# Gated attention on eight cores: the first own diagonal block moves from the end of the kernel into its first group

## The diff under test

The four tiles of diagonal block 0 are put into the first group, right behind the two tiles of block 0 in that group. Their score copies for transposing go to a view `s_early` of the buffer `weight`, which is in use only later. The last stage has 12 tiles instead of 16, and the steps at which the four normalisations run are now listed. The last two of eight column sums of x, that TensorE took at steps 4 and 7, and ScalarE's copy of them, stand ahead of the flag.

```diff
+EARLY = (0,)
...
+            if g == 0 and blk in EARLY:
+                for t in range(TPB):
+                    add("direct", blk * TPB + t, blk, t, True, t == 0, t == TPB - 1)
+                accs.append(blk)
...
     for i in range(QB):
+        if i in EARLY:
+            continue
         for t in range(TPB):
             add("direct", i * TPB + t, i, t, True, t == 0, t == TPB - 1)
...
-    OWN0 = TILES - QB * TPB
-    OWN_ACC0 = len(accs) - QB
+    LATE = [i for i in range(QB) if i not in EARLY]
+    OWN0 = TILES - len(LATE) * TPB
+    accs_of = [[n for n, blk in enumerate(accs) if blk == b] for b in range(QB)]
...
+        s_early = weight[:, QB * BLK // 2:QB * BLK // 2 + TPB * BLK].rearrange("p (t n) -> p t n", t=TPB)
...
+        WHOLE = [2, 5, 7, 7]
+        GATHERED = [3, 6, 8, 8]
+        OWNED = [3, 6, 8, 9]
+        SPREAD = [4, 7, 9, 9]
+        NORMALISED = [4, 7, 10]
...
+        def mirrored(tile):
+
+            return s_early if tile.blk in EARLY else s_mem[:, LATE.index(tile.blk) % 2]
...
             nc.scalar.mul(nb2[:], b2c[:], -1.0).then_inc(par_done, 1)
+            row_of_x()
             low(1)
...
-                if tile.blk == 0 and tile.t == 0:
+                if tile.blk == LATE[0] and tile.t == 0:
                     act.wait_ge(fold_low, FOLDS)
...
-                    if tile.o == PER_GROUP // 2 - 1:
-                        row_of_x()
...
                 after = k - LAG - OWN0
-                if after >= TPB - 1 and after % TPB == TPB - 1 and after // TPB < QB - 1:
-                    whole_sums(after // TPB)
-                if after == QB * TPB - 5:
-                    whole_sums(QB - 1)
+                for i in range(QB):
+                    if after == WHOLE[i]:
+                        whole_sums(i)
...
-                if after >= TPB and after % TPB == 0 and after // TPB <= QB - 1:
-                    own_sums(after // TPB - 1)
-                if after == QB * TPB - 3:
-                    own_sums(QB - 1)
-                if after > TPB and after % TPB == 2 and after // TPB <= QB - 1:
-                    normalise_context(after // TPB - 1)
+                for i in range(QB):
+                    if after == OWNED[i]:
+                        own_sums(i)
+                for i in range(QB - 1):
+                    if after == NORMALISED[i]:
+                        normalise_context(i)
...
-            for i in range(NB - 2):
+            for i in range(NB - 1):
                 sums_x(i)
             turned_low(0)
+            sums_x(NB - 1).then_inc(xs_ps, 1)
             pe.wait_ge(vmin_done, 1)
...
             for k in range(GROUP, TILES + LAG):
-                if k == 2 * GROUP:
-                    sums_x(NB - 2)
-                if k == 3 * GROUP + 1:
-                    sums_x(NB - 1).then_inc(xs_ps, 1)
                 if k < TILES:
                     scores(tiles[k])
...
-                if after >= TPB and after % TPB == 0 and k < TILES:
-                    gather_sums(after // TPB - 1)
-                if after >= TPB and after % TPB == 2 and k < TILES:
-                    spread_sums(after // TPB - 1)
+                for i in range(QB - 2):
+                    if after == GATHERED[i]:
+                        gather_sums(i)
+                    if after == SPREAD[i]:
+                        spread_sums(i)
```

More of the change, by code:

```diff
@@ L140, in attention_gate_kernel @@
     GROUPS = OTHERS // PER_GROUP
-    OWN0 = TILES - QB * TPB
-    OWN_ACC0 = len(accs) - QB
+    LATE = [i for i in range(QB) if i not in EARLY]
+    OWN0 = TILES - len(LATE) * TPB
+    accs_of = [[n for n, blk in enumerate(accs) if blk == b] for b in range(QB)]
+    copied = [0]
+    for tile in tiles:
+        diagonal = tile.kind == "direct" and tile.pair is None
+        copied.append(copied[-1] + bool(tile.kept or (diagonal and tile.t < TPB - 1)))
     PAIR0 = others[-1].k + 1
@@ L443, in copies_by @@
         def copies_by(tile):
-            return len(keeping) + tile.blk * (TPB - 1) + min(tile.t + 1, TPB - 1)
+            return copied[tile.k + 1]
+        def mirrored(tile):
+            return s_early if tile.blk in EARLY else s_mem[:, LATE.index(tile.blk) % 2]
         def cols(blk):
@@ L684, in keep_scores @@
                 act.wait_ge(sub_done, tile.v + 1)
-                if tile.blk == 0 and tile.t == 0:
+                if tile.blk == LATE[0] and tile.t == 0:
                     act.wait_ge(fold_low, FOLDS)
-                if tile.blk == 1 and tile.t == 0:
+                if tile.blk == LATE[1] and tile.t == 0:
                     for t in range(TPB):
@@ L691, in keep_scores @@
                     later = slice((tile.t + 1) * P, BLK)
-                    nc.scalar.copy(s_mem[:, tile.blk % 2, tile.t, later], ps[:, tile.bank, later]).then_inc(copy_done, 1)
+                    nc.scalar.copy(mirrored(tile)[:, tile.t, later], ps[:, tile.bank, later]).then_inc(copy_done, 1)
             def fold_exps(tile):
@@ L896, in add_context @@
                 to = cacc[:, :, cols(tile.blk)]
-                if n < QB:
+                if n == accs_of[tile.blk][0]:
                     nc.vector.tensor_copy(to, ps[:, bank:bank + CH, :]).then_inc(acc_done, 1)
@@ L959, in normalise_context @@
                     dve.wait_ge(zb_done, i + 1)
-                    dve.wait_ge(acc_done, OWN_ACC0 + i + 1)
+                    dve.wait_ge(acc_done, accs_of[i][-1] + 1)
                     by = ps[:, side_bank(i), :]
@@ L963, in normalise_context @@
                     dve.wait_ge(zw_done, 1)
-                    dve.wait_ge(acc_done, OWN_ACC0)
+                    dve.wait_ge(acc_done, accs_of[i][-2] + 1)
                     by = z_wide
@@ L1011, in _ @@
                     add_weight(others[w - W_LAG])
-                if w % PER_GROUP == 0 and 1 <= w // PER_GROUP <= GROUPS:
+                if w >= 0 and w % PER_GROUP == 0 and 1 <= w // PER_GROUP <= GROUPS:
                     row_sums(w // PER_GROUP - 1)
@@ L1090, in free_bank @@
                 if before.kept:
-                    pe.wait_ge(copy_done, keeping[before.k] + 1)
+                    pe.wait_ge(copy_done, copies_by(before))
                 if before.pair is not None:
                     pe.wait_ge(fold_exp, folded(before) + 1)
-                elif before.kind == "direct":
+                elif before.kind == "direct" and before.t < TPB - 1:
                     pe.wait_ge(copy_done, copies_by(before))
@@ L1123, in scores @@
                     kept = [keep[:, unit, :] for _, unit in tile.taken]
-                    copies = sum(1 for at in keeping if at < tile.k - tile.o % PER_GROUP)
+                    copies = copied[tile.k - tile.o % PER_GROUP]
                 else:
-                    kept = [s_mem[:, tile.blk % 2, u, :] for u in range(tile.t if tile.pair is None else 0)]
-                    copies = copies_by(tile) - (tile.t < TPB - 1)
+                    kept = [mirrored(tile)[:, u, :] for u in range(tile.t if tile.pair is None else 0)]
+                    copies = copied[tile.k]
                 new = len(kept) * P
@@ L1293, in _ @@
                     other_sums(k - OWN0 - TPB, 1)
[L1294 to L1300, removed]
+                for i in range(QB - 2, QB):
+                    if after == GATHERED[i]:
+                        gather_sums(i)
+                for i in range(QB - 2, QB):
+                    if after == SPREAD[i]:
+                        spread_sums(i)
             pe.wait_ge(pin_done, 1)
```

## The program it belongs to

```python
# x: (4, 256, 64, 64) float32, so C = 256, N = H * W = 4096
mu, var = mean(x, axis=1), var(x, axis=1)
x_flat = ((x - mu) * rsqrt(var + EPS)).reshape(B, C, N)
correlation = einsum('bcn,bcm->bnm', x_flat, x_flat)      # symmetric
attn = softmax(correlation, axis=-1)
context = einsum('bcm,bnm->bcn', x_flat, attn)
s = mean(context + x, axis=(2, 3))
cw = sigmoid(relu(s @ w1.T + b1) @ w2.T + b2)
out = x + gamma * (context * cw[:, :, None, None])
```

## Baseline

| | |
|---|---|
| time, median of 3 runs | 423.77 us (423.53 to 426.18) |
| span of the profiled execution, slowest core | 421.6 us |
| spans of the eight cores | 416.8 to 421.6 us |
| TensorE (PE) busy | 391.8 us, 93% |
| VectorE (DVE) busy | 345.6 us, 82% |
| ScalarE (ACT) busy | 275.5 us, 65% |
| GpSimd (POOL) busy | 115.6 us, 27% |
| chain that ended last | PE 68%, DVE 12%, issue 7% |
| 30 to 35 us | PE 3.11, DVE 4.64, ACT 4.38 us of 5 busy |
| 35 to 40 us | PE 3.34, DVE 4.38, ACT 2.48 us of 5 busy, granted PE clock 0.78 |
| 50 to 60 us | PE 10.00, DVE 7.33, ACT 7.80 us of 10 busy |

### Profiler output for the unedited kernel

The page is one execution under the profiler, slowest core; times in us unless marked ns, Lnnn a source line. Parts: engine busy times, 40 slices in busy tenths (PEclk is TensorE's granted clock), DMA queues, the critical chain, the costliest instruction groups (busy, mean ns, idle before and its releaser), DMA issues.

```text
span 421.6 us, 6718 instructions; the slowest of 8 cores (416.8 to 421.6 us)
## 1 busy us (share of the span) xinstructions
PE 391.8 (93%) x2114; PEld 190.9 (45%) x2114; DVE 345.6 (82%) x603; ACT 275.5 (65%) x619; POOL 115.6 (27%) x155
## 2 busy tenths in 40 slices
PE   5696999999999999999999999869999999999980
PEld 0132445445445455455554545324444445566650
DVE  4889667879989989999999999958787786558985
ACT  2767497787776877876968777846567675345510
POOL 3886322213122222222223131321222122033100
PEclk9988999999999999999999999989999999999986
DMA  8857322534435343535354444995797986955306
GB/s 239 222 88 128 76 51 50 89 63 70 81 60 90 56 85 61 100 52 100 63 88 77 76 80 70 162 163 101 134 141 127 124 158 113 249 95 103 62 0 200
DMA packets 59606, 43.71 MB, mean 104 GB/s; under 512 B 44913, under 2 KB 45233, under 8 KB 59570
## 3 DMA queue, kind: packets, MB, share of 16 engines
q0 software_dynamic: 13392, 24.39, 34.3%
q1 hardware_dynamic: 46178, 18.89, 21.6%
HBM read 6.43 MB, written 2.10 MB: 20 GB/s over the span
## 4 chain that ended last, share of the span: by engine, by line
PE 68%; DVE 12%; issue 7%; ACT 4%; DMA 4%; POOL 2%; SPq 2%; DVEq 0%; ACTq 0%; POOLq 0%
PE ps L1133 30%; PE ps L1158 24%; PE ps L1175 8%; DVE cacc L901 3%; DVE weight L921 3%; ACT e_ring L722 2%; DVE t_ring L864 2%; PE ps L1139 2%; DMA store<-xt 1%; DMA keep<-keep 1%; DVE store L1062 1%; POOL xTl L571 1%; DMA xl<-xTl 1%; ACT eh_ring L717 1%; SPq L473 1%
## 5 line engine op out<-in xcount | busy, mean ns | idle before, releaser
L583 POOL DMA_DIRECT2D zsum<-e_ring x93 | 81.2, 873 | 257.8 <-ACT e_ring L722 244.9
L864 DVE SCALAR_TENSOR_TENSOR t_ring<-ps,shift 128x512 f32<-128x512 f32 x104 | 71.5, 688 | 50.9 <-PE ps L1133 41.2
L1133 PE MATMUL ps<-xh 128*128 128x512 f16 (+3 forms) x288 | 105.5, 367 | 5.9 <-DMA xl<-xTl 3.6
L717 ACT ACTIVATE eh_ring<-t_ring 128x512 f16<-128x512 f32 x104 | 65.3, 628 | 63.1 <-DVE t_ring L864 45.6
L676 ACT ACTIVATE store<-ps,nbias 128x512 f32<-128x512 f32 x128 | 86.4, 677 | 30.4 <-DVE weight L921 29.0
L1133 PE MATMUL ps<-xh,xl 128*128 128x512 f16 (+3 forms) x288 | 105.4, 367 | 0.0
L1133 PE MATMUL ps<-xl,xh 128*128 128x512 f16 (+3 forms) x288 | 105.4, 367 | 0.0
L921 DVE SCALAR_TENSOR_TENSOR weight<-store,rz_row,weight 128x512 f32<-128x512 f32 x120 | 89.5, 746 | 0.8
L1158 PE MATMUL ps<-eh_ring,xTh 128*128 128x512 f16 x208 | 79.6, 383 | 1.3 <-DVE el_ring L872 1.3
L1158 PE MATMUL ps<-el_ring,xTh 128*128 128x512 f16 x208 | 79.8, 384 | 0.0
L1158 PE MATMUL ps<-eh_ring,xTl 128*128 128x512 f16 x208 | 79.6, 383 | 0.0
(11 more groups left out here) (118 smaller groups left out, 346.5 us busy)
## 6 DMA issues: line engine op xcount, KB each, us to landing
zsum<-e_ring POOLq DMA_DIRECT2D x93, 256.0 KB, 3.4
store<-xt SPq DMA_DIRECT2D x8, 512.0 KB, 8.7
store<-xq SPq DMA_DIRECT2D x4, 512.0 KB, 9.1
out<-store SPq DMA_DIRECT2D x7, 256.0 KB, 3.7
keep<-keep SPq DMA_TRANSPOSE x24, 3.6
out<-store SPq DMA_DIRECT2D x2, 128.0 KB, 2.6
xh<-xTh SPq DMA_TRANSPOSE x8, 3.3
xl<-xTl SPq DMA_TRANSPOSE x6, 3.1
```

The lines of the kernel that those rows point to most:

```text
L583: nc.gpsimd.dma_start(zsum[:, z_copy[v], cols(tile.blk)], e_ring[:, v % E_SLOTS, :], accum_op=ALU.add).then_inc(z_added[v % E_SLOTS], 16)
L717: nc.scalar.activation(eh_ring[:, v % RING, :], t_ring[:, v % EXPONENTS, :], ACT.Exp).then_inc(eh_done, 1)
L864: nc.vector.scalar_tensor_tensor(t_ring[:, tile.v % EXPONENTS, :], ps[:, tile.bank, :], float(2.0 ** (-2 * XS)), shift[:, cols(tile.blk)], ...
L1133: last = nc.tensor.matmul(wide(ps[:, slot, new:]), a[:, tile.row, k, :], channels(c, k, tile.blk * TPB + len(kept), TPB - len(kept)), star ...
```

## Timing with the edit

Run time stayed within half a per cent, up by 0.43%.

The change made the kernel slightly slower. It took 425.76 us (median of 20 runs, 424.77 to 427.89) against 423.75 us for the kernel before (20 runs); the ratio is 1.0043, 95% interval 1.003 to 1.0057. The prediction was 417.5 us.

A forecast was written before the change was run, and what follows sets the result against it. TensorE was taken to set the pace wherever the change acts. From 423.8 us, 9.1 us of filled holes came off and 3.0 us for ScalarE and VectorE went back: 417.7, stated as 417.5 us, range 414.8 to 421.5.

The forecast's parts named there:

- block out of the last stage: End of kernel: four tiles leaving save 9.2 us of TensorE; last steps turn VectorE-bound, taking back 1.5 us.
- two sums of x ahead of the flag: Front: sums of 1.88 and 2.05 us move to where TensorE idles, so should cost nearly nothing there.
- block in the first group: Front: the block's 9.2 us come into a stretch with holes; ScalarE and VectorE load takes back 1.5 us.
- holes: First group, 28.54 to 42.87 us: TensorE's sums, wait for xl's transpose and slower matmul starts, 9.1 us together.
- slow case: First group: ScalarE and VectorE cannot take the tiles; full 9.2 us, key blocks 2 us later; about 427 us, chance 0.04.

## Afterwards

### Why the prediction was wrong

The forecast gain failed at two terms of its sum, and one stage was missing from it. The main cause is the first: the block of four tiles was to fit for the greater part into idle time of TensorE in the first group, and there it cost its full 9.1 us.

| term | forecast, us | measured, us (medians over the cores) |
|---|---|---|
| block out of the last stage | -9.2 + 1.5 = -7.7 | -7.5 |
| two sums of x ahead of the flag | -3.9 | -1.8 |
| block in the first group | +9.2 - 5.2 + 1.5 = +5.5 | +9.1 |
| two stages in the middle | none | +4.1 (+2.6 between the slowest cores) |

The forecast terms add up to -6.1 us; the measured change is +2.0 us. The stages are those of one execution of each kernel, and row sums of the first group mark the end of the front.

**The price of the block at the end: right in size, its cause only in part.** The prediction took 9.2 us of TensorE time out of the last stage and gave 1.5 us back, because four normalisations beside 12 tiles instead of 16 would turn VectorE into the limit. The stage from `weight_columns` (TensorE's matmuls that sum the weights, early in the last stage) to the last context fell from 51.4 to 43.9 us, by 7.5 us; the forecast was 7.7 us. Of the 1.7 us that stayed, TensorE's waits for VectorE make 0.8 us; the rest was not traced.

**The step that failed first: the block was to fill the holes in the first group, less 1.5 us.** The prediction counted 9.1 us of holes, of which 3.9 us are the two sums that move away and 5.2 us are idle time and half clock, for the block to use. It used none. With the sums of x moved alone the first row sums come at 61.5 us (medians over the cores), with the block as well at 70.6 us: the block adds 9.1 us, its full time on TensorE. The prediction subtracted idle time of TensorE from TensorE's work, but asked of the block's inputs only whether key block 0 was there. Its second tile needs ScalarE's copy of the first tile's scores, and that copy stands in ScalarE's order behind the exponentials, row exponentials and cast of the tiles before, which start only when VectorE has done its preparation; it ended at 34.9 us while TensorE had stood since 31.4 us. A wait for a transpose of xl, the low part of x, was exchanged for one of 3.5 to 4.4 us for this copy, with the half clock behind it as before. The hole itself was read on one core: that wait was 3.55 us on the slowest core before, but 1.0 to 4.0 us over the eight, 2.3 us in the median. With the early tiles computed in full, without copies, this wait vanished, and the kernel took 423.15 us instead of 425.76 us in spite of 1.2 us more of matmuls. So the hole could be used in part; about a third of the block's work fitted then. The prediction did name the load of ScalarE and VectorE (4.38 and 4.64 of 5 us busy) but priced it at 1.5 us. Its slow case, at 0.04, had the block's full 9.2 us in front, as it came; the 427 us that it gave are near the measured time partly by luck, as it counted neither the gain of the sums nor the middle, and put 2 us on the later key blocks, which no run shows.

**The sums of x were to be nearly free ahead of the flag: half right.** Moved alone they made the kernel 1.2 us faster (422.39 us, ratio 0.9968, interval 0.9948 to 0.9989), not 3.9 us. TensorE's idle time ahead of the flag, at most 2.2 us, was shorter than the 3.9 us of the sums, so the flag's matmul came 1.0 us later (20.3 to 21.3 us in the median). And one of the sums had stood just ahead of the wait for xl; without it TensorE waits longer there (5.5 instead of 3.6 us on the profiled cores).

**What was missing from the sum: two stages that the change does not touch got 4.1 us longer (medians; 2.6 us between the slowest cores).** The four early tiles move about 110 instructions of TensorE's stream ahead, and with them the point at which its next 16 KB of instructions are fetched over DMA queue 8: from 280 to 284 us, behind the wait for the first pair's transposes, to 274 to 276.5 us, among them. That queue 8 carries TensorE's instructions is read from this: increments put only into TensorE's stream moved its fetch, by about 10 us for 96 of them in the changed kernel and by 13 us for 110 in the kernel before. Behind the fetch the traffic sinks to 14 GB/s in one slice, TensorE's wait for those transposes grows from 2.65 to 4.6 us (medians), and the longer pause is followed by 6.8 us at 1.2 GHz on six of eight cores. With the fetch moved away, 2.4 of the 4.1 us go; the rest is a stretch of 3.4 us at 1.2 GHz on six of eight cores, which also stands there with the sums of x moved alone, and whose cause stays open. The fetch is the main cause of the kernel's coming out slower instead of unchanged: with 96 idle increments that push the fetch ahead of the transposes, and nothing else changed, the changed kernel took 423.72 us, ratio 0.9993 to the kernel before (0.9974 to 1.0013) instead of 1.0043; with 110 of them the kernel before took 425.71 us, ratio 1.0044 (1.0018 to 1.007). In the Trainium skill, Runtime: NRT & Kernel Launch, section Instruction fetch mechanics, instructions come in blocks of 16 KiB or 256 instructions over the sequencer's own DMA queue, and the cost of crossing from one to the next is called mostly hidden. The trace agrees with the size of the block (one packet of 16384 bytes) and with its being hidden from TensorE itself, which ran 198.9 us of groups at the same pace in all eight kernels; it was not hidden from the transposes of another queue.

So the whole is: the end (-7.5 us) and the front (+9.1 us for the block, -1.8 us for the sums) cancel, and of the middle the 2 us remain by which the kernel was slower; moving the fetch takes them away. Why the packets stall for longer than the fetch's own bytes need is not shown by any run.

### What to carry to other kernels

Idle time of an engine can be filled only by work whose inputs the other engines can deliver at that moment: before moving work into a hole, follow its first handoff through the in-order queues of the engines that feed it, and not only the hole's length. When instructions are added, removed or moved on an engine with a long unrolled stream, look where the instruction-queue packets of the DMA view fall before and after, above all near a stage that waits for small-packet transfers. A cheap test for such an effect is about a hundred semaphore increments on which nobody waits, placed behind running matmuls.

### What the runs showed of the hardware that was not expected

- 96 or 110 semaphore increments without any effect on data changed the time of a kernel of 424 us by 0.5%, in either direction: 425.76 to 423.72 us, and 423.75 to 425.71 us.
- Their own cost depends on the place. At the start of the changed kernel's stream, where nothing else ran on TensorE, 56 of them stood 0.15 us apart and delayed its first matmul to 9.5 us on all eight cores (from 4.1 to 6.9 us) and the first row sums by 3.8 us; two per step among matmuls left the stage at 198.9 us.
- One 16 KB instruction packet of 1.0 to 1.9 us is followed by 256-byte transpose packets that stand for up to 1.65 us, although the packet is only 0.6% of the DMA time in that stretch. The length differs from core to core: in the changed kernel the cores with packets of 0.97 and 1.31 us waited 3.2 and 2.7 us, those with 1.80 and 1.74 us waited 5.5 and 4.8 us. The order isn't strict: one with 1.19 us waited 4.5 us.
- The stage behind the wait took 76.2 us on the cores with no dip of the clock, 77.5 to 77.9 us on those with one of 3.4 us and 78.3 to 79.1 us on those with one of 6.8 us. The short dip also came on most cores when the wait was no longer than before (2.8 us), so the wait's 2 us more cost 0.6 us in clock, not the whole 2.2 us.
